# A graph network's node update moved into its edge loop, with tiles taken in order of their step count

**Profiler page.** The page is one execution under the profiler, slowest core; times in us unless marked ns, Lnnn a source line. Parts: engine busy times, 40 slices in busy tenths (PEclk is TensorE's granted clock), DMA queues, the critical chain, the costliest instruction groups (busy, mean ns, idle before and its releaser), DMA issues. The chain is left out here.

```text
span 5596.0 us, 104798 instructions
## 1 busy us (share of the span) xinstructions
PE 3733.5 (67%) x20835; PEld 3292.8 (59%) x20836; DVE 4007.1 (72%) x15198; ACT 2136.7 (38%) x6206; POOL 3338.0 (60%) x3473
## 2 busy tenths in 40 slices
PE   5911266666566566656698666776767777777797
PEld 3711155565556556555576666766767677677564
DVE  8599566666666666666633788888888888888655
ACT  1211122222222222222233655555555555555323
POOL 0000477777777777777500777777777777777310
PEclk6555577667876766787655899888898888888898
DMA  3200344444444444444322444444444444444201
GB/s 110 60 0 0 102 130 128 130 131 129 128 130 130 130 129 130 130 130 129 103 73 69 106 100 103 100 101 102 101 103 101 104 100 101 102 100 103 52 23 59
DMA packets 609827, 558.60 MB, mean 100 GB/s; under 512 B 372594, under 2 KB 475339, under 8 KB 609384
## 3 DMA queue, kind: packets, MB, share of 16 engines
q0 software_dynamic: 133952, 329.07, 21.8%
q1 hardware_dynamic: 475816, 228.86, 15.6%
HBM read 525.30 MB, written 38.57 MB: 101 GB/s over the span
## 5 line engine op out<-in xcount | busy, mean ns | idle before, releaser
L1429 POOL DMA_INDIRECT crows<-c,cols x1664 | 1664.9, 1001 | 511.0 <-issue 475.0
L906 POOL DMA_INDIRECT bxrows<-bx,cols x1664 | 1609.3, 967 | 508.3 <-issue 506.6
L945 PE MATMUL scattered<-bxrows,hotw 128*128 128x129 f32 x3328 | 730.3, 395 | 598.9 <-DVE hotw L1029 598.3
L945 PEld LDWEIGHTS scattered<-bxrows,hotw 128*128 128x128 f32 x3328 | 643.5, 288 | 677.8 <-DVE acc L1026 651.6
L1485 PE MATMUL scattered<-z,hotw 128*128 128x129 f32 x3328 | 629.7, 365 | 542.1 <-DVE hotw L1603 542.1
L1485 PEld LDWEIGHTS scattered<-z,hotw 128*128 128x128 f32 x3328 | 580.1, 267 | 581.0 <-issue 563.4
L935 PE MATMUL pre<-near,hotT 128*128 x3328 | 614.7, 360 | 202.3 <-DVE h L1005 170.3
L1470 PE MATMUL pre<-w1e,efT 128*128 128x129 f32 x3328 | 683.1, 288 | 71.2 <-DVE h L1573 62.8
L935 PEld LDWEIGHTS pre<-near,hotT 128*128 128x128 f32 x3328 | 568.6, 266 | 256.3 <-issue 256.3
L1582 DVE SCALAR_TENSOR_TENSOR z<-h,rstd,ln_g 128x128 f32<-128x128 f32 x1664 | 574.3, 345 | 157.7 <-issue 157.7
L1026 DVE TENSOR_TENSOR acc<-acc,scattered 128x129 f32 x1664 | 467.2, 281 | 272.2 <-ACT mask L983 269.5
(11 more groups left out here) (230 smaller groups left out, 5273.9 us busy)
## 6 DMA issues: line engine op xcount, KB each, us to landing
spread<-place_rows SPq DMA_DIRECT2D x416, 256.0 KB
ef<-in_edge_attr SPq DMA_DIRECT2D x1664, 32.0 KB
bxrows<-bx,cols POOLq DMA_INDIRECT x1664
crows<-c,cols POOLq DMA_INDIRECT x1664
cols<-columns SPq DMA_DIRECT2D x416, 8.0 KB, 1.9
bx<-in_x SPq DMA_DIRECT2D x1, 6250.0 KB
xs<-in_x SPq DMA_DIRECT2D x48, 128.0 KB
bx<-ab SPq DMA_DIRECT2D x48, 128.0 KB, 1.8
```

Source lines behind the costliest of these rows:

```text
L906: pool.indirect_dma_start(out=bx[q][:, k, 0:2 * D], out_offset=None, in_=s.bx[:, :], in_offset=bass.IndirectOffsetOnAxis(ap=cols[q][:, 0, ...
L945: last = nc.tensor.matmul(out[:, k // 2, k % 2, 0:W], hotw[v % 2][:, k, :], bx[v][:, k, D:D + W], start=True, stop=True)
L1429: pool.indirect_dma_start(out=crows[q][:, k, 0:D], out_offset=None, in_=s.c[:, :], in_offset=bass.IndirectOffsetOnAxis(ap=cols[q][:, 0, k: ...
```

**Starting point.**

| what | value |
|---|---|
| median of three executions | 5605.35 us |
| the profiled execution | 5597.95 us, span 5596.0 us |
| TensorE busy | 3733.5 us (67%) |
| VectorE busy | 4007.1 us (72%) |
| ScalarE busy | 2136.7 us (38%) |
| GpSimd busy | 3338.0 us (60%) |
| HBM read, written | 525.30 MB, 38.57 MB |

**Computes.**

```python
row, col = src, dst
h = relu(x[row] @ W1[:d] + x[col] @ W1[d:] + b1)      # per edge
mask = sigmoid(h @ W2 + b2)
seg_sum = segment_sum(mask, row)
agg = segment_sum((mask / (seg_sum[row] + 1e-9))[:, None] * x[col], row)
out_emb = where(deg > 0, 0.5 * x + 0.5 * agg, x)      # per node
x1 = layernorm(x + relu(out_emb @ Wl + bl))
# the second layer needs, per node, x1 @ W1[:d] and x1 @ W1[d:2d] + b1
```

**Change tried.** The node stage is gone as a stage; its work is done inside the loop over groups, one pair of tiles every four groups. A pair starts at a fixed slot, 19 + 4i, and its operations stand in the slots 0 to 15 after that one, behind the group's own work on each engine. After the last group the slots run on to 226 with node work alone.

So that a pair is complete at a fixed place, the schedule orders the tiles of each layer by their number of steps, fewest first (the last tile stays last), and the order is stored for the loops to read. Each engine reads the two tile numbers of its pair into registers. The rings of four buffers become single buffers, `x` is loaded twice per pair, and the biases are added by VectorE (`bias` in all partitions) instead of by a product of three rows on TensorE.

The diff, cut to its core:

```diff
@@ schedule_stage, VectorE (per layer)
-                    dve.tensor_tensor(final[l][0:TILES, :], few[l][0:TILES, 0:1], s.part_f[0:TILES, 0:1],
-                                      ALU.add).then_inc(chain[l], 1)
-                    dve.tensor_scalar(past[l][0:TILES, :], s.step_f[0:TILES, :], final[l][0:TILES, :], None,
-                                      ALU.is_gt).then_inc(past_made[l], 1)
+                    dve.tensor_copy(cnt[l][:, :], few[l][0:TILES, 0:2]).then_inc(chain[l], 1)
...
+                    dve.scalar_tensor_tensor(key[l][:, :], size[l][:, :], float(P), part_big[:, :],
+                                             ALU.mult, ALU.add).then_inc(chain[l], 1)
...
+                    dve.scalar_tensor_tensor(smaller[l][:, :], key_row[l], key[l][:, 0:1], ones_sq[:, :],
+                                             ALU.is_lt, ALU.mult, accum_out=rank[l][:, :]).then_inc(chain[l], 1)
...
+                    dve.scalar_tensor_tensor(before[l][:, :], key_row[l], key[l][:, 0:1], size_row[l][:, :],
+                                             ALU.is_le, ALU.mult, accum_out=last_step[l][:, :]).then_inc(chain[l], 1)
...
+                    dve.tensor_scalar(past[l][:, :], s.step_f[0:TILES, :], last_step[l][:, 0:1], None,
+                                      ALU.is_ge).then_inc(chain[l], 1)
...
+                    dve.scalar_tensor_tensor(inside[l][:, :], s.step_f[0:TILES, :], first_step[l][:, 0:1],
+                                             past[l][:, :], ALU.is_ge, ALU.subtract).then_inc(past_made[l], 1)
@@
+PAIRS = TILES // 2
+START = 19
+FILL = 9
+def loop_slots(engine, steps, nodes, last):
+    def body(o):
+        for q in range(R):
+            steps(o * R + q, q, o)
+            nodes(o * R + q, q, o)
+    body(0)
+    with engine.Fori(1, 4) as o:
+        for q in range(R):
+            steps(o * R + q, q, o)
+    for o in range(4, FILL):
+        body(o)
+    with engine.Fori(FILL, BODIES) as o:
+        body(o)
+    for g in range(GROUPS, last + 1):
+        steps(g, g % R, g // R)
+        nodes(g, g % R, g // R)
+
+def pair_at(q, o, phase):
+    if (q - START - phase) % R:
+        return None
+    i = o + (q - START - phase) // R
+    if isinstance(i, int) and not 0 <= i < PAIRS:
+        return None
+    return i
@@
-def edge_stage0(nc, s, ins):
+def layer0_stage(nc, s, ins):
+    LAST = START + 4 * (PAIRS - 1) + 15
...
+        def two_tiles(engine, i):
+            if isinstance(i, int) and i == PAIRS - 1:
+                return load_values(nc, engine, tile_order[0:1, 2 * i:2 * i + 1], TILES - 2) + (TILES - 1,)
+            return load_values(nc, engine, tile_order[0:1, bass.ds(i * 2, 2)], TILES - 2)
@@ ScalarE (two of five phases)
+                    i = pair_at(q, o, 1)
+                    if i is not None:
+                        tiles = two_tiles(mybir.EngineType.Activation, i)
+                        act.wait_ge(factors, i + 1)
...
+                        for t in range(2):
+                            last = nc.scalar.activation(scaled[:, t, :], acc[:, bass.ds(tiles[t], 1), 0:D],
+                                                        ACT.Copy, scale=ka[:, t, :])
...
+                    i = pair_at(q, o, 6)
+                    if i is not None:
+                        act.wait_ge(var_made, i + 1)
...
+                        nc.scalar.activation(std[:, :], mv[:, :, 1], ACT.Sqrt,
+                                             bias=eps[:, 0:1]).then_inc(std_made, 1)
@@ VectorE
+                def nodes(g, q, o):
+                    i = pair_at(q, o, 5)
+                    if i is not None:
+                        dve.wait_ge(y_made, i + 1)
...
+                        dve.tensor_tensor(y[:, :, :], y_ps.rearrange("p (t d) -> p t d", t=2),
+                                          bias[:, 0:1, :].to_broadcast([P, 2, D]), ALU.add).then_inc(y_read, 1)
+                        dve.wait_ge(y_read, i + 1)
+                        dve.wait_ge(xb_in, i * 32 + 32)
+                        dve.sem_inc(dve_go, 1)
+                        dve.scalar_tensor_tensor(y[:, :, :], y[:, :, :], 0.0, xb[:, :, :],
+                                                 ALU.max, ALU.add).then_inc(y_sum, 1)
+                    i = pair_at(q, o, 1)
+                    if i is not None:
+                        dve.wait_ge(scaled_made, i + 1)
+                        dve.wait_ge(xa_in, i * 32 + 32)
...
+                        for t in range(2):
+                            last = dve.scalar_tensor_tensor(mixed[:, t, :], xa[:, t, :], kx[:, t, :], scaled[:, t, :],
+                                                            ALU.mult, ALU.add)
+                        last.then_inc(mixed_made, 1)
+                    i = pair_at(q, o, 5)
...
+                            last = dve.bn_stats(stats[:, t, :], y[:, t, :])
+                        last.then_inc(stats_made, 1)
...
+                            last = dve.bn_aggr(mv[:, t, :], stats[:, t, :])
+                        last.then_inc(var_made, 1)
+                    i = pair_at(q, o, 7)
...
+                        dve.reciprocal(rstd[:, :], std[:, :]).then_inc(rstd_made, 1)
+                    j = pair_at(q, o, 11)
...
+                        dve.tensor_tensor(c[:, :, :], cd_ps[:, :, 0:D],
+                                          bias[:, 1:2, :].to_broadcast([P, 2, D]), ALU.add).then_inc(c_made, 1)
+                    if i is not None:
+                        dve.wait_ge(rstd_made, i + 1)
...
+                            last = dve.tensor_scalar(x1[:, t, :], y[:, t, :], mv[:, t, 0:1], rstd[:, t:t + 1],
+                                                     ALU.subtract, ALU.mult)
+                        last.then_inc(x1_made, 1)
+                    i = pair_at(q, o, 0)
+                    if i is not None:
+                        tiles = two_tiles(mybir.EngineType.DVE, i)
+                        dve.wait_ge(added, min(g - 1, GROUPS) * G if isinstance(g, int) else g * G - G)
...
+                            last = dve.tensor_copy(sums[:, t:t + 1, :], acc[:, bass.ds(tiles[t], 1), D:W])
+                        last.then_inc(summed, 1)
+                        dve.wait_ge(summed, i * 3 + 1)
...
+                        dve.tensor_scalar(half[:, :, :], sums[:, :, :], 0.0, 0.5, ALU.is_gt, ALU.mult)
+                        dve.tensor_scalar(den[:, :, :], sums[:, :, :], 1e-9, None, ALU.add).then_inc(summed, 1)
...
+                        dve.tensor_scalar(kx[:, :, :], half[:, :, :], -1.0, 1.0, ALU.mult, ALU.add)
+                        dve.reciprocal(has_edges[:, :, :], den[:, :, :]).then_inc(summed, 1)
...
+                        dve.tensor_tensor(ka[:, :, :], half[:, :, :], has_edges[:, :, :], ALU.mult).then_inc(factors, 1)
@@ program
-                edge_stage0(nc, s, ins)
-                node_stage0(nc, s, ins)
+                layer0_stage(nc, s, ins)
```

**Outcome.**

| | before | after |
|---|---|---|
| median | 5570.77 us (4 executions, 5527.76 to 5609.06) | 5299.47 us (4 executions, 5289.88 to 5352.78) |
| profiled execution, its span | 5597.95 us, 5596.0 us | 5289.88 us, 5288.0 us |
| VectorE busy | 4007.1 us (72%) | 4096.3 us (77%) |
| GpSimd busy | 3338.0 us (60%) | 3334.9 us (63%) |

Every ratio in this document compares fast executions alone, those within 1.5% of the fastest of the same kernel.

A forecast was written before the change was run, and what follows sets the result against it. GpSimd's gathers were taken to bound the first edge stage, with the node work hidden in VectorE's waits: 5605 - 284 (node stage) + 45 (last pairs) + 25 (slower GpSimd) + 15 (ranking) = 5406 us, range 5345 to 5500 us, 8 times in 10.

The forecast's parts named there:

- GpSimd sets the loop's pace: First edge stage: GpSimd's gathers, 967 ns each with 0.3 us of issue between, set a group's 10.1 us.
- a pair needs 6 to 7 us of VectorE and 8.4 us are free in four groups: First edge stage: a pair's moved node work on VectorE fits, narrowly, into its 8.4 us wait for gathered rows.
- the final pairs and the barrier leave 45 us of the node stage's time: After the last group: the last pairs' chain of sixteen slots, closing stores and barrier still take some 45 us.
- GpSimd may lose 25 us beside a busier VectorE: First edge stage: GpSimd keeps its pace or runs a little slower, with 25 us allowed for it.
- the ranking of the tiles by their steps costs 15 us: Ahead of the first gather: about twenty short vector operations per layer, 0.15 to 0.34 us each, cost some 15 us.
- the sum can start from 5605 us, with no term for the stages ahead of the change: Whole kernel: the sum began at 5605 us and changed only node stage, last pairs, GpSimd allowance and ranking.
- waits, register loads and two exchanges of ScalarE's table could bring a pair to 13 us on VectorE and make it the bound: Rival in the loop: 13 us instead of 7 per pair, VectorE sets the pace, about 5630 us; slower given 0.04.
- the feared 225 us: Rival's cost in the loop: VectorE 4.6 us over per pair, 225 us in all; slower given 0.04.

**Why the prediction was right about the cause and missed the time.**

The main cause is what was forecast: the node stage is hidden in a loop whose pace GpSimd's gathers set. From the last gather of the first edge stage to the first of the second it took 296.46 us and takes 44.57 us, while the gathers themselves span 2118.47 us with VectorE's work for 45 of the 49 pairs of tiles done beside them and 2115.91 us without the pair work. With the tile order alone, and the node stage left behind the loop, that stretch is 296.14 us and the time is unchanged (ratio 1.0006, interval 0.9949 to 1.0062). Another 64.1 us of the 308.0 us between the two profiled executions are not the change's: the preparation ahead of it was short in one and long in the other.

- That GpSimd sets the loop's pace: right. With half of the gathers left out they span 139.4 us less and GpSimd waits for TensorE; with 4.73 us more on VectorE per pair they span 96.2 us more, 2.1 us for each of 46 pairs, so 2.6 us still fitted in.
- That a pair needs 6 to 7 us of VectorE and 8.4 us are free in four groups: right. VectorE's wait for gathered rows fell from 8.4 to 2.0 us in four groups of steps, so a pair costs 6.4 us.
- That the final pairs and the barrier leave 45 us of the node stage's time: right, 44.57 us; but what it is taken from was mis-sized. The forecast took 284 us for the node stage, from a window that began 10 us after the last gather; the stretch from gather to gather is 296.46 us, and 251.9 us were won, not 239.
- That GpSimd may lose 25 us beside a busier VectorE: too much by 22 us. A gather takes 968 ns over the whole kernel where it took 967 ns, and the loop is 2.6 us longer.
- That the ranking of the tiles by their steps costs 15 us: 10.3 us were measured, and about 9 us with the ranking alone.
- That the sum can start from 5605 us, with no term for the stages ahead of the change: this step failed, and with it the range of 5345 to 5500 us. The preparation ahead of the schedule (the first products of the nodes with the weights, the sorting of the edges), whose work is as it was but for one small store and one memset, ended at 583.56 us in the profiled execution before and at 519.49 us in the one after. Neither length belongs to the change: among the five kernels made from the changed one it ended at 580.90, 580.73 and 582.36 us in three and at 520.11 and 517.78 us in two. For the kernel before, two of the four executions took 5605.35 and 5609.06 us and two 5527.76 and 5536.18 us; the forecast set out from the upper two, near the profiled execution's 5597.95 us, which had the long preparation. Three of the changed kernel's four executions lie at 5289.88 to 5299.73 us, the profiled one with the short preparation among them, and one at 5352.78 us. As far as these two profiles tell, it is luck that the measured median has the short preparation: with the 64.1 us added, 5299.47 us would be 5363.6 us, inside the range. The stages from the schedule on give 308.0 - 64.1 = 243.9 us, against the 199 us of the forecast; this rest of 44.9 us is made up of the three sizes above (12.9, 22.4 and 4.7 us) and the 4.9 us by which the second edge stage and what follows it were shorter.
- That waits, register loads and two exchanges of ScalarE's table could bring a pair to 13 us on VectorE and make it the bound: they did not, at 6.4 us a pair. A table load takes 1283 ns, and VectorE's wait for the mask rose from 1.3 to 2.6 us in one group of four. A slowdown near the feared 225 us did come in a run, from a cause that the forecast didn't have: with five short operations per pair added, the loop's code lay so that VectorE lost 6.2 us in every turn, and the gathers spanned 2295.57 us. With five longer operations and the code moved by 60 instructions they spanned 2120.26 us. The slow loop fetches its instructions anew, 260 packets of them in the whole execution, where the kernel with the code moved has 51.

What stays open is why the preparation takes one of two lengths. In an 80 us window TensorE, busy throughout, did 483 matmuls at a granted clock of 1.00 after the change and 270 at 0.50 before it, but 269 at 1.00 in the run with the tile order alone, and 269 or 270 at 1.00 in three more. The Trainium skill ("TensorE: Matmul & The Clock Gate", section "Seeing it yourself") warns that the clock's events in a trace have been seen to be unreliable; that would fit the windows with 269 and 270 matmuls at 1.00, and no run here shows that it is the reason.

**What to carry to other kernels.**

A stage that leaves the pacing engine idle can be taken into a loop that the engine bounds, at almost no cost (2.6 us here), as long as its cost on the next busiest engine stays below that engine's wait for the pacing one. Read that wait (8.4 us in four groups here), sum the moved operations against it (6.4 us), and measure the win from the pacing engine's last operation to its next first one. A long loop body has a second budget that no busy time shows: after any change to the code, look for idle time without a releaser behind the loop's jump back, and for packets of the instruction queue inside the loop (five a turn in the slow loops here, none in the others); if they are there, move the code before judging the change. And set a forecast against executions whose untouched stages have the same length.

**What the runs showed that was not expected.**

- Where a loop's code lies can cost more than what it does. Five operations of 0.39 us in all per pair added 177.1 us to the loop (2295.57 against 2118.47 us), while 24 operations of 4.73 us added 96.2 us; with five operations, 60 instructions ahead of the loop took the cost away. The slow loops bring in five packets of instructions in every turn, the others none.
- The same matmul of the preparation runs at two speeds, and the granted clock in the records does not always tell which. TensorE's group of 128x128 products from 100 to 180 us (count, busy us, mean ns) after the change, and with the tile order alone, both at a granted clock of 1.00:

```profile
L488 PE MATMUL abp<-w,xT 128*128 128x128 f32 x277 | 54.9, 300 | 0.0
```

```profile
L488 PE MATMUL abp<-w,xT 128*128 128x128 f32 x153 | 50.8, 461 | 0.0
```

- GpSimd's pace in issuing gathers hardly depends on VectorE: 967, 968 and 970 ns for a gather with VectorE busy 1411.16 of 2117.26 us (before), 1585.68 of 2118.47 us (after) and with five operations more per pair and the code moved. In the other kernels it is 957 to 976 ns.
